# Two attention layers in one kernel: the first piece of values moved behind the last score tile, 22 value places, and new seams

## What was changed

In the steady part TensorE makes values(n-1, 0) behind scores(n, 12) instead of ahead of it, directly followed by values(n-1, 1), so that the projection of pair n-2 comes after both and directly ahead of the transposition of the maxima. The ring of value tiles has 22 places instead of 20. GpSimd's bias and rotation of the second layer's keys is done in two parts (tiles 0 to 7, 8 to 12), spread over places 3, 4 and 5 of a batch. The denominators of the last pair are summed half by GpSimd, half by VectorE, and its output goes to a bank of its own. At the start of the second layer the statistics are taken in three parts, and VectorE instead of GpSimd makes the rotated sources of batch 0.

```diff
-    VR = 20
+    VR = 22
@@ GpSimd
+            def half_sums(n):
+                pool.wait_ge(ex, 7 * n + 4)
+                nc.gpsimd.tensor_tensor(acc[:, 0:2 * W], SP[:, n % NB, 0:2, :]..., SP[:, n % NB, 4:6, :]..., ALU.add).then_inc(half_done, 1)
+                ...
             for n in range(NP):
-                partial_sums(n)
-                if KV_POOL_AT.get(p) == "bias":
-                    key_value_bias(b)
-                if KV_POOL_AT.get(p) == "rest":
-                    pool.wait_ge(psum_done, 5 * (n + 1))
-                    key_turn(b)
+                if n < NP - 1:
+                    partial_sums(n)
+                else:
+                    half_sums(n)
+                if p == 3:
+                    key_value_bias(b, 0)
+                if p == 4:
+                    key_turn(b, 0)
+                if p == 5:
+                    key_value_bias(b, 1)
+                    key_turn(b, 1)
@@ TensorE, the loop over pairs
-                if prev:
+                if n == NP:
                     values(n - 1, 0)
+                    values(n - 1, 1)
+                    values(n - 1, 2)
+                    denominators(n - 2)
+                    values(n - 1, 3)
                 if now and p in KV_THIRD:
                     layer1_kv(n, KV_THIRD[p])
 
                 if now:
                     scores(n, KT - 1)
+                if prev and n < NP:
+                    values(n - 1, 0)
+                    values(n - 1, 1)
+                if now:
                     make_v(n, 3)
                 if old:
                     project(n - 2)
-                if prev:
-                    values(n - 1, 1)
                 if now:
                     turn_maxima(n)
@@ VectorE, the loop over pairs
+            def other_half(n, step):
+                ...
-                if old:
+                if old and n < NP:
                     weigh(n - 2)
...
+                if n == NP:
+                    other_half(n - 1, 0)
+                    weigh(n - 2)
+                    other_half(n - 1, 1)
+                    add(n - 2)
+                if n == NP + 1:
+                    weigh(n - 2)
+                    add(n - 2)
@@ second layer, GpSimd
-            for b in range(2):
-                self_sources(b)
-            for b in range(2):
-                self_values(b)
+            self_values(0)
+            self_sources(1)
+            self_values(1)
@@ second layer, VectorE
+    FIRST, SECOND, THIRD = range(0, 1), range(1, 3), range(3, B)
-            for b in range(2):
-                for qt in range(QT):
-                    self_biases(b, qt)
+            for qt in range(QT):
+                self_biases(0, qt)
+            first_sources()
+            for qt in range(QT):
+                self_biases(1, qt)
```

More of the change, by code:

```diff
@@ L88, in layer0_setup @@
     epsc = sb("epsc", [P, 1])
-    mq, mk = sb("mq32", [P, 2 * P]), sb("mk32", [P, P])
+    mq, mk = room[:, 6144:6144 + 2 * P], room[:, 6144 + 2 * P:6144 + 3 * P]
     ident_in, nw_in, wq_in, wk_in = sem("ident_in"), sem("nw_in"), sem("wq_in"), sem("wk_in")
@@ L328, in layer0_attention, with value_bank @@
         sub, ex = sem("sub"), sem("ex")
-        psum_done = sem("psum_done")
+        psum_done, half_done, fold_done = sem("psum_done"), sem("half_done"), sem("fold_done")
+        def value_bank(n):
+            return pO if n < NP - 1 else ring[0]
         v_mm, v_ev = sem("v_mm"), sem("v_ev")
@@ L336, in layer0_attention @@
         padded, ones_set = sem("padded"), sem("ones_set")
+        KEY_PARTS, KEY_GROUPS = (slice(0, 8), slice(8, KT)), (4, len(KVG))
         CTX_AT = {0: 0, 1: 1, 2: 2, 3: 3}
@@ L340, in layer0_attention @@
         KV_THIRD = {2: 1, 3: 3, 4: 5, 5: 6}
-        KV_POOL_AT = {4: "bias", 5: "rest"}
         def value_tiles(n, beat):
@@ L352, in value_tiles @@
             return [] if beat == 1 else [(m, 3 * i + (0, None, 1, 2)[beat])]
+        W = 2 * LQ
         block = ctx.enter_context(nc.Block())
@@ L391, in _ @@
                     load(b + 2)
-                sp.wait_ge(kv_done, b + 1)
+                sp.wait_ge(kv_done, 2 * (b + 1))
                 sp.dma_start(kv_dram[b], kv[:].rearrange("p t n -> p (t n)")).then_inc(kv_out, 16)
@@ L404, in _ @@
             half = HD1 // 2
-            W = 2 * LQ
             def partial_sums(n):
@@ L422, in partial_sums @@
                                         piece(n, 3).rearrange("p t q -> p (t q)"), ALU.add).then_inc(psum_done, 1)
-            def key_value_bias(b):
-                pool.wait_ge(kv_ev, (b + 1) * len(KVG))
-                nc.gpsimd.tensor_tensor(kv[:], kv[:], bkv[:].unsqueeze(1).broadcast_to([P, KT, 2 * D]),
+            def half_sums(n):
+                pool.wait_ge(ex, 7 * n + 4)
+                nc.gpsimd.tensor_tensor(acc[:, 0:2 * W], SP[:, n % NB, 0:2, :].rearrange("p t q -> p (t q)"),
+                                        SP[:, n % NB, 4:6, :].rearrange("p t q -> p (t q)"), ALU.add).then_inc(half_done, 1)
+                pool.wait_ge(ex, 7 * n + 5)
+                pool.wait_ge(half_done, 1)
+                nc.gpsimd.tensor_tensor(acc[:, 0:2 * W], SP[:, n % NB, 8:10, :].rearrange("p t q -> p (t q)"), acc[:, 0:2 * W],
+                                        ALU.add).then_inc(half_done, 1)
@@ L427, in key_value_bias, with key_turn @@
+            def key_value_bias(b, part):
+                t = KEY_PARTS[part]
+                pool.wait_ge(kv_ev, b * len(KVG) + KEY_GROUPS[part])
+                nc.gpsimd.tensor_tensor(kv[:, t], kv[:, t], bkv[:].unsqueeze(1).broadcast_to([P, t.stop - t.start, 2 * D]),
                                         ALU.add).then_inc(kv_bias, 1)
-            def key_turn(b):
-                pool.wait_ge(kv_bias, b + 1)
+            def key_turn(b, part):
+                t, k = KEY_PARTS[part], 2 * b + part + 1
+                h, rh, w = heads[:, t], rheads[:, t], t.stop - t.start
+                pool.wait_ge(kv_bias, k)
@@ L431, in key_turn @@
                 for lo, hi in ((0, half), (half, 0)):
-                    last = nc.gpsimd.tensor_tensor(rheads[:, :, :, lo:lo + half], heads[:, :, :, hi:hi + half],
-                                                   sink[:, :, lo:lo + half].unsqueeze(2).broadcast_to([P, KT, H1, half]), ALU.mult)
+                    last = nc.gpsimd.tensor_tensor(rh[:, :, :, lo:lo + half], h[:, :, :, hi:hi + half],
+                                                   sink[:, t, lo:lo + half].unsqueeze(2).broadcast_to([P, w, H1, half]), ALU.mult)
@@ L434, in key_turn @@
                 last.then_inc(kv_rot, 1)
[L435 to L438, removed]
+                pool.wait_ge(kv_rot, k)
+                nc.gpsimd.tensor_tensor(h, h, cosk[:, t].unsqueeze(2).broadcast_to([P, w, H1, HD1]), ALU.mult).then_inc(kv_cos, 1)
@@ L440, in _ @@
+                pool.wait_ge(kv_cos, k)
+                nc.gpsimd.tensor_tensor(kv[:, t, 0:D], kv[:, t, 0:D], rot[:, t], ALU.add).then_inc(kv_done, 1)
             for n in range(NP):
-                partial_sums(n)
                 b, p = n // NP0, n % NP0
-                if KV_POOL_AT.get(p) == "bias":
-                    key_value_bias(b)
-                if KV_POOL_AT.get(p) == "rest":
-                    pool.wait_ge(psum_done, 5 * (n + 1))
-                    key_turn(b)
-                    pool.wait_ge(kv_done, b + 1)
+                if n < NP - 1:
+                    partial_sums(n)
+                else:
+                    half_sums(n)
@@ L450, in _ @@
+                if p in (3, 4, 5) and n < NP - 1:
+                    pool.wait_ge(psum_done, 5 * (n + 1))
+                if p == 3:
+                    key_value_bias(b, 0)
+                if p == 4:
+                    key_turn(b, 0)
+                    pool.wait_ge(kv_done, 2 * b + 1)
+                if p == 5:
+                    key_value_bias(b, 1)
+                    key_turn(b, 1)
+                    pool.wait_ge(kv_done, 2 * b + 2)
         @block.tensor
@@ L509, in values @@
                 pe.wait_ge(v_ev, KT * (n // VP) + GROUPS[j][-1] + 1)
-                if j == 0:
+                if j == 0 and n < NP - 1:
                     after(pe, o_ev, n)
@@ L514, in values @@
                     for h in range(2):
-                        last = nc.tensor.matmul(pO[h * HD0:(h + 1) * HD0, 0:LQ], V[0:w, (KT * (n // VP) + kt) % VR, n % VP * P + h * HD0:n % VP * P + (h + 1) * HD0],
+                        last = nc.tensor.matmul(value_bank(n)[h * HD0:(h + 1) * HD0, 0:LQ], V[0:w, (KT * (n // VP) + kt) % VR, n % VP * P + h * HD0:n % VP * P + (h + 1) * HD0],
                                                 SP[0:w, n % NB, tile_slot(kt), h * LQ:(h + 1) * LQ], start=kt == 0, stop=kt == KT - 1)
@@ L535, in denominators @@
             def denominators(n):
-                pe.wait_ge(psum_done, 5 * (n + 1))
+                if n < NP - 1:
+                    pe.wait_ge(psum_done, 5 * (n + 1))
+                else:
+                    pe.wait_ge(fold_done, 5)
```

(102 more changed lines are left out.)

## The program it belongs to

```python
def layer0(x, ctx):
    q, k, v = heads(rmsnorm(x) * norm_w @ wq), heads(ctx @ wk), heads(ctx @ wv)
    return x + merge(softmax(q @ k.T) @ v) @ wo

def layer1(x, y):
    x = x + causal_attention(rope(heads(ln(x) @ sa_wq + sa_bq)), rope(...), ...) @ sa_wo + sa_bo
    x = x + attention(rope(heads(ln(x) @ ca_wq + ca_bq)), rope(heads(y @ ca_wk + ca_bk)), heads(y @ ca_wv + ca_bv)) @ ca_wo + ca_bo
    return x + gelu(ln(x) @ fc1_w + fc1_b) @ fc2_w + fc2_b
```

## Baseline

| | before |
|---|---|
| median of 3 runs | 2452.28 us |
| profiled execution: time | 2453.62 us |
| profiled execution: span | 2451.7 us |
| TensorE busy | 2348.2 us, 96% |
| VectorE busy | 1938.4 us, 79% |
| ScalarE busy | 1746.0 us, 71% |
| GpSimd busy | 1227.9 us, 50% |
| TensorE busy in 1440 to 1460, 1460 to 1480, 1480 to 1500 us | 9.30, 6.35, 11.79 us |
| granted clock there, as a share of full speed | 0.74, 0.50, 0.67 |

### Its profile

One profiled execution on the slowest core, in us unless ns is written; L12 is line 12 of the kernel. 1 busy time (PEld: TensorE's weight loads), 2 busy tenths in 40 slices (PEclk: granted clock), 3 DMA queues, 4 the chain that ended last, 5 costly groups with the idle time before them and its releaser, 6 DMA issues. The chain is left out here.

```text
span 2451.7 us, 41961 instructions
## 1 busy us (share of the span) xinstructions
PE 2348.2 (96%) x15776; PEld 1439.7 (59%) x15776; DVE 1938.4 (79%) x3205; ACT 1746.0 (71%) x2679; POOL 1227.9 (50%) x604
## 2 busy tenths in 40 slices
PE   7999999999999999999999967999999999999997
PEld 5766666666666667667667634544444444444444
DVE  6888888889888888898888864576778778787862
ACT  6777777777777777777777734655777777777774
POOL 2687587686696596696696783421211112011000
PEclk9999999999999999999999977999999999999998
DMA  3000000000000000000000001000100000000001
GB/s 89 14 1 29 14 1 29 14 29 1 14 29 1 15 29 15 1 28 1 1 29 1 1 32 47 1 1 15 43 29 22 8 29 29 1 29 1 1 1 27
DMA packets 26918, 43.24 MB, mean 18 GB/s; under 512 B 3032, under 2 KB 24032, under 8 KB 24672
## 3 DMA queue, kind: packets, MB, share of 16 engines
q1 hardware_dynamic: 26720, 40.56, 4.8%
HBM read 25.87 MB, written 14.68 MB: 17 GB/s over the span
## 5 line engine op out<-in xcount | busy, mean ns | idle before, releaser
L1713 DVE TENSOR_REDUCE la_mxc<-la_ring 128x1 f32<-128x402 f32 x1024 | 536.4, 571 | 139.7 <-PE la_ring L1349 127.1
L687 ACT ACTIVATE SP<-SP 128x1024 f32<-128x1024 f32 (+1 forms) x448 | 440.7, 1005 | 231.0 <-DVE SP L810 230.3
L1545 ACT ACTIVATE la_pT<-la_st 128x1024 f32<-128x1024 f32 (+1 forms) x448 | 454.1, 1025 | 147.2 <-PE la_st L1379 111.5
L680 ACT COPY SP<-S 128x512 f32<-128x512 f32 (+1 forms) x832 | 467.4, 592 | 96.4 <-PE S L470 58.7
L798 DVE TENSOR_TENSOR mxk<-S,mxk 128x512 f32<-128x512 f32 (+1 forms) x704 | 485.1, 689 | 56.8 <-ACT SP L680 9.7
L810 DVE TENSOR_TENSOR SP<-SP,pM 128x1024 f32<-128x1024 f32 (+1 forms) x448 | 500.1, 1136 | 0.8 <-PE pM L532 0.8
L409 POOL TENSOR_TENSOR acc<-SP 128x2048 f32<-128x2048 f32 x64 | 294.4, 4600 | 281.2 <-ACT SP L687 280.6
L515 PE MATMUL pO<-SP,V 128*64 128x256 f32 (+1 forms) x3328 | 418.1, 389 | 8.2 <-DVE OA L818 8.2
L468 PE MATMUL S<-qh,cTh 128*128 128x512 f32 (+1 forms) x832 | 346.1, 416 | 1.0 <-DVE mxk L798 0.8
L413 POOL TENSOR_TENSOR acc<-SP,acc 128x2048 f32<-128x2048 f32 x64 | 293.1, 4579 | 82.8 <-ACT SP L687 81.5
L470 PE MATMUL S<-qh,cTl 128*128 128x512 f32 (+1 forms) x832 | 327.7, 394 | 0.0
(11 more groups left out here) (215 smaller groups left out, 3167.3 us busy)
## 6 DMA issues: line engine op xcount, KB each, us to landing
kv_scratch<-kv SPq DMA_DIRECT2D x8, 1664.0 KB, 5.8
la_kvb<-kv_scratch SPq DMA_DIRECT2D x8, 1664.0 KB, 7.3
ctx_tok<-in_ctx SPq DMA_DIRECT2D x8, 768.0 KB
out<-xs SPq DMA_DIRECT2D x4, 256.0 KB, 2.3
xs<-in_x SPq DMA_DIRECT2D x1, 896.0 KB, 8.8
SP<-in_L_xattn_wq SPq DMA_DIRECT2D x1, 512.0 KB, 4.0
SP<-in_L_xattn_wk SPq DMA_DIRECT2D x1, 512.0 KB, 4.9
V<-in_L_xattn_wv SPq DMA_DIRECT2D x1, 512.0 KB, 6.1
```

What stands on the lines that cost most here:

```text
L680: nc.scalar.copy(SP[0:w, n % NB, tile_slot(t), :], ring[(KT * n + t) % RING][0:w, :]).then_inc(s_ev, 1)
L687: nc.scalar.activation(tiles, tiles, ACT.Exp).then_inc(ex, 1)
L1545: nc.scalar.activation(pT[0:w, i % 3, :], st[i % 2][0:w, :], ACT.Exp).then_inc(ex, 1)
L1713: nc.vector.reduce_max(mxc[:, c % 2, qt, j, k:k + 1], bank(("M", c, m))[:, 0:CH], AX.X).then_inc(r_dve, 1)
```

## On the chip

The kernel now needs 3.0% more time.

| | before | changed |
|---|---|---|
| median | 2451.86 us (4 runs, 2448.06 to 2452.34) | 2523.48 us (4 runs, 2521.66 to 2525.53) |
| profiled execution: span | 2451.7 us | 2519.8 us |
| last turn of the maxima (end of the steady pairs) | 1433.95 us | 1518.20 us |
| from there to the end of the span | 1017.8 us | 1001.6 us |

The changed kernel is slower, by a ratio of 1.0296 (95% interval 1.0278 to 1.0314). The last two lines of the table already split it: the steady pairs lose 84.3 us, everything behind them gains 16.2 us in the profiled pair of executions. The two median times are 71.6 us apart.

What follows compares the result with a forecast made beforehand. TensorE and VectorE together were taken to set the first layer's pace. From 2452 us, 68 us were added for longer steady pairs and 13 us taken off for the seam: 2507 us, range 2468 to 2528 us.

Steps and rivals of the forecast that it cites:

- The main cause: Steady pairs of the first layer: TensorE stands about 1.8 us at the last score tile until tile 8's maximum ends.
- The second part: End of a steady pair: the turn of the maxima also waits for VectorE's addition to x, 0.41 us plus handovers.
- three places "cancel": Three of eight pairs a batch: key-value tiles and the wait of up to 1.1 us at the projection cancel the loss.
- more value places remove no wait: Ring of value tiles in the steady pairs: the larger ring was said to take away no wait; no gain counted.
- The seams: End of first layer and start of second: 10 us saved at the last fold, 3 us at the first sources.
- The strongest way to the other side: Steady pairs: VectorE slides, tile 8's maximum comes early, no stall; about 2437 us; chance of faster 0.14.

## Afterwards

### Why the prediction was right, and which of its steps were wrong

The changed kernel takes 2523.48 us instead of 2451.86 us. The forecast was 2507 us, in a range of 2468 to 2528 us, slower with a chance of 0.82: direction and range held, and two steps of the sum did not. The main cause of the loss is a wait of TensorE: the moved piece of values used to cover the time until VectorE had freed the PSUM bank of the last score tile, and now TensorE stands there in every pair, for up to 2.0 us, 58.2 us in 1200 us.

**The main cause, forecast and shown.** The last score tile of a pair (tile 12) goes into the PSUM bank of tile 8 and may be written only when VectorE has taken tile 8's maximum. The old order made a piece of values of 1.95 us in just that time; the change moved it behind the tile. The forecast said that TensorE would stand for about 1.8 us, and that the step to the next turn of the maxima would be 1.9 us longer in a pair without key-value work. The trace shows a wait of 1.83 us and a step of 23.23 instead of 21.33 us. With the old order of both pieces in the changed kernel the time was 2424.89 us, so the new order alone costs 98.6 us (some 2 us less if one allows for the kernel before, which took 2449.64 us beside this run and 2451.86 us beside the changed kernel). With only the first piece put back it was 2459.65 us, 63.8 us less than the changed kernel, and with TensorE left as it is and tile 8's maximum 1.13 us earlier on VectorE, 2458.96 us, 64.5 us less, as TensorE's wait went from 1.83 to 0.70 us. This last run settles that it is the wait for tile 8's maximum, not the mere order of TensorE's work.

**The second part, forecast in the same sum.** With both pieces ahead of the projection nothing lies between the projection and the turn of the maxima, which needs the same bank: the turn waits 0.61 us for the addition to x in every pair. With only the first piece put back this wait is what remains, and the time is 34.8 us above that with both back. Both forecasts rest on the same reading: VectorE's order did not change and had no gap between a pair's first maximum and its addition to x, so what TensorE loses at one point VectorE loses at the next (it stands 1.84 us for the projection), and nothing is given back.

**The step that was mis-sized: three places "cancel".** The forecast counted 1.9 us in four places of eight, 1.2 us in one and nothing in three, 68 us in all, because key-value tiles on TensorE would fill the wait and the wait at the projection would go. Against the changed kernel with the old order, the steps are longer by 1.9 us in places 0, 1, 6 and 7, and by 1.0 to 1.2 us in all four others, 12.0 us a batch and 96 us over eight. Against the kernel before they are longer by 10.4 us a batch, 83 us over eight, where the forecast's own 8.8 us a batch would be 70 us, not 68. The key-value tiles fill only a part: TensorE waits at the score tile in these places too, and the 0.61 us at the turn come in every place. The pace is then the round trip from VectorE's maximum of tile 8 through TensorE's last score tile, pieces and projection back to VectorE's addition to x: the step is 23.1 to 23.4 us in places 3 to 7, whatever TensorE's key-value work. The wait of up to 1.1 us at the projection was in one place of the batch only, and it had another cause, as the next step says.

**The step that was wrong: "more value places remove no wait".** They removed one. The kernel before with 22 value places alone took 2439.14 us, 11.1 us less. ScalarE's copy of a value tile had waited up to 2.4 us for TensorE to finish with its place (29.1 us in 1200 us), and the exponentials and the key-value copy behind it were late, for which the projection waited. The forecast saw the projection's wait and put it down to the key-value copy, the last link; it did not ask for what that copy waited. In the sum this error and the one above pull against each other, and that is luck: if the places are worth 11.1 us in the new order too, which was not run, the changed kernel without them would take about 2535 us, above the range.

**The seams held.** The forecast was 13 us: 10 at the drain of the first layer, where the last fold of the denominators is halved between GpSimd and VectorE, and 3 at the start of the second layer. The traces have 33.8 against 23.8 us for the drain, and 19.3 against 15.9 us from there to the first transposed sources. The drain was 33.8 and 33.7 us in the two kernels with the old seam and 23.8 us in all five with the new one. In medians, the changed kernel with the old order is 14.2 us faster than the kernel before with 22 places, and that holds the seams and the split rotation, of which the steady pairs have about 2 us by the traces.

Put together from medians: 98.6 us for the order, less 11.1 us for the places, less 14.2 us for seams and rotation, is 73.3 us; measured were 71.6 us. These terms are differences between neighbouring kernels and add up of themselves; the 1.6 us left over is only the kernel before, 2450.22 us in the one set of runs and 2451.86 us in the other. The strongest way to the other side, that VectorE would slide against TensorE so that tile 8's maximum came early, did not happen: VectorE goes without a gap from the first maximum of the pair to the last, and its next wait, for the projection, comes behind tile 8's maximum.

### What to carry to other kernels

Work that seems to stand at a free place in the order may be what covers a wait: before moving it, look at what the instruction behind it waits for, and at when that ends; here a piece of 1.95 us covered 1.8 us of a wait for a PSUM bank in half of the pairs, and part of it in the others. Where two engines hand work to each other several times in each round, a wait of one can be a wait of the other at the next hand-over, and the period is then the round trip, not the busy time of either: here TensorE is busy for 93% and VectorE for 82% of the steady stretch of the changed kernel. And follow a wait back to its first link: a late copy that delays the critical engine may itself be late for a buffer with too few places; here two more gave 11.1 us.

### What the runs showed of the hardware that was not expected

TensorE's granted clock fell from 2.4 to 1.2 GHz in the middle of dense work. In the kernel with the first piece behind the score tile and the second behind the projection, TensorE is busy for 1141.35 us of the 1200 us from 200 us on, and its longest waits there are 2.0 us; yet in ten of its steady pairs (seven in this stretch) the clock was at half for a few microseconds, and sixteen matmuls took 3.39 us instead of 1.95 us behind a wait of 1.83 us. Such a pair took 1.6 us longer. The changed kernel had three falls in its steady pairs, and the one with tile 8's maximum taken earlier had one. All fourteen begin right behind a wait for the bank of the last score tile, of 1.8 to 3.2 us. The four kernels without such waits in the steady pairs (the kernel before, the same with 22 places, and the changed kernel with both pieces or with the first alone put back) had no such fall there. So such a wait can bring a second loss behind it. It does not always: 52 pairs of the 1200 us have the wait, and seven of them the fall; and why the changed kernel, with the same waits and one more at the turn (1110.72 us busy), had only one in that stretch, is not shown. The Trainium skill, page "TensorE: Matmul & The Clock Gate", section "A second HAM failure mode: psum-queue depth-cycling", describes a bf16 kernel in which "the PE micro-idles between MM groups frequently enough that HAM oscillates" (HAM is its word for what governs the clock), and puts the loss on the throughput. The traces here agree for float32 work, in that the clock falls behind short waits for a PSUM bank: about 16 us in the kernel with ten falls.
